# The normalised x made on GpSimd, and four buffers for the one-hot tables

### What does this kernel compute?

```python
def _gin_agg(h, src, dst, eps, n_nodes):
    agg = jax.ops.segment_sum(h[src], dst, num_segments=n_nodes)
    return (1.0 + eps) * h + agg
...
    h = _gin_agg(x, src, dst, eps1, n)        # x here is layernorm(x)
    h = jax.nn.relu(h @ W1a + b1a)
    h = jax.nn.relu(h @ W1b + b1b)
    h = _gin_agg(h, src, dst, eps2, n)
    h = jax.nn.relu(h @ W2a + b2a)
    out = h @ W2b + b2b
...
    x = x + _L0_gnn_ref(_layernorm(x, axis=-1), edge_index, ...)
    x = x + _L0_ffn_ref(_layernorm(x, axis=-1)[None], ...)[0]   # top 2 of 8 experts, gelu between two products
```

### What was edited?

GpSimd now does all three operations on a tile of x, one tile behind the other, as soon as the row statistics are there: it normalises tile t, rounds tile t-1 and takes the rest of tile t-2. ScalarE does none of them. The tables of the one-hot groups have four buffers (`TB = 4`) in place of two, each a tile of its own; they lie partly over the tables that are dead by then (`edge_*`, `from_c`, `in_c`, `begun`). VectorE now waits for the group of four before, and the loops of VectorE and TensorE have four groups a turn in place of two. The number of groups stays 88.

```diff
--- before.py
+++ after.py
@@ -18,6 +18,7 @@
 DT = 16
 NB = 8
 IG = 7
+TB = 4
 SG = 5
 BW = 4
 UB = 3
@@ -43,7 +44,7 @@
     CLAST = CHUNKS - (CB - 1) * P
     ATILES = NP // DT
     ITEMS = CHUNKS + ATILES - 1
-    IGROUPS = -(-ITEMS // (2 * IG)) * 2
+    IGROUPS = -(-ITEMS // (TB * IG)) * TB
     IPAD = IGROUPS * IG
     MC = TILES * DT
 
@@ -61,7 +62,7 @@
     RW = D + 1
     assert H == 512 and D == 256 and E == 8 and TAIL > 0 and CTAIL > 0 and CFULL == CHUNKS - 1
     assert TILES == QG * SG and BLKS * BW - TILES == BW - 1 and SLAST == P and MC <= 512
-    assert CB == 4 and CLAST == 32 and ITEMS < IPAD and IGROUPS % 2 == 0 and IPAD <= 1024
+    assert CB == 4 and CLAST == 32 and ITEMS < IPAD and IGROUPS % TB == 0 and IPAD <= 1024
     assert ATILES % 8 == 0 and NB * 512 == 4096 and IG + 1 == 8 and (SW // DT) % 2 == 0
 
     with ExitStack() as ctx:
@@ -128,10 +129,10 @@
 
 
         o = 0
-        pick_m = at(o, "pick_m", [P, 2, IG, MC], F16)
+        pick_m = [at(o + h * IG * MC * 2, f"pick_m{h}", [P, IG, MC], F16) for h in range(TB)]
+        pick_s = [at(o + h * IG * P * 2 + TB * IG * MC * 2, f"pick_s{h}", [P, P, IG], F16) for h in range(TB)]
+
         o += 2 * IG * MC * 2
-        pick_s = at(o, "pick_s", [P, 2, P, IG], F16)
-        o += 2 * IG * P * 2
         edge_k, edge_h, edge_l = (at(o + k * CB * P * 2, f"edge_{c}", [P, CB, P], F16) for k, c in enumerate("khl"))
         o += 3 * CB * P * 2
         from_c = at(o, "from_c", [P, CB, IPAD], F16)
@@ -140,6 +141,7 @@
         o += CB * IPAD * 2
         begun = at(o, "begun", [P, CB, ATILES], F16)
         o += CB * ATILES * 2
+        o = max(o, TB * IG * (MC + P) * 2)
         item_h = at(o, "item_h", [P, IPAD], F16)
         o += IPAD * 2 + 16
         col_h = at(o, "col_h", [P, MC], F16)
@@ -447,12 +449,27 @@
                                base=0, pattern=[[1, P]], channel_multiplier=-1).then_inc(consts, 1)
             pool.iota(col_g[:, :, :], [[1, P], [0, IG]], base=0, channel_multiplier=0, **f32).then_inc(consts, 1)
 
+            def norm(t):
+                pool.tensor_scalar(xp_f[:, t, 1, :], xp_f[:, t, 1, :], ln[:, 4, t:t + 1], ln[:, 5, t:t + 1],
+                                   ALU.mult, ALU.add).then_inc(xn_made, 1)
+
+            def round_x(t):
+                pool.wait_ge(xn_made, t + 1)
+                pool.tensor_copy(xp[:, t, 0, :], xp_f[:, t, 1, :]).then_inc(xn_hi, 1)
+
             def split_x(t):
                 pool.wait_ge(xn_hi, t + 1)
                 pool.tensor_tensor(xp[:, t, 1, :], xp_f[:, t, 1, :], xp[:, t, 0, :].bitcast(F32), ALU.subtract).then_inc(xp_made, 1)
 
-            for t in range(TILES):
-                split_x(t)
+
+            pool.wait_ge(rstd_made, 1)
+            for t in range(TILES + 2):
+                if t < TILES:
+                    norm(t)
+                if 1 <= t <= TILES:
+                    round_x(t - 1)
+                if t >= 2:
+                    split_x(t - 2)
 
             for t in range(DIRECT, FULL):
                 j = staged_slot(t) % 2
@@ -528,7 +545,6 @@
             act.activation(ln[:, 1, :], ln[:, 0, :], ACT.Sqrt).then_inc(root_made, 1)
 
 
-
             end_of = [act.alloc_register(f"end_of{k}") for k in range(4)]
             end = act.alloc_register("end")
 
@@ -537,20 +553,11 @@
 
             def clear(p):
                 act.copy(pair(p), zero[:, :].rearrange("p (a b) -> p a b", a=1).to_broadcast([P, 2, MC])).then_inc(bank_free, 1)
-
-            def norm(t):
-                act.activation(xp_f[:, t, 1, :], xp_f[:, t, 1, :], ACT.Identity,
-                               bias=ln[:, 5, t:t + 1], scale=ln[:, 4, t:t + 1]).then_inc(xn_made, 1)
-
-            def round_x(t):
-                act.wait_ge(xn_made, t + 1)
-                act.copy(xp[:, t, 0, :], xp_f[:, t, 1, :]).then_inc(xn_hi, 1)
 
             act.wait_ge(tables_made, 2)
             act.wait_ge(cols_read, 2)
             for p in range(NB // 2):
                 clear(p)
-            act.wait_ge(rstd_made, 1)
             for p in range(ATILES // 2):
                 if p % 4 == 0:
                     act.load(end_of, ends[0:1, p:p + 4])
@@ -564,10 +571,6 @@
                 if p + NB // 2 < ATILES // 2:
                     act.wait_ge(evac, p + 1)
                     clear(p)
-                if p % 4 == 0 and p // 4 < TILES:
-                    norm(p // 4)
-                if p % 4 == 2 and p // 4 < TILES:
-                    round_x(p // 4)
 
             def take_sums(b):
                 act.wait_ge(ring_used, group_of(0, b, QG))
@@ -679,16 +682,16 @@
             reg = [pe.alloc_register(f"item{k}") for k in range(IG + 1)]
             turn = pe.alloc_register("turn")
             pe.wait_ge(tables_made, 2)
-            with pe.Fori(0, IGROUPS // 2) as n:
-                for h in range(2):
+            with pe.Fori(0, IGROUPS // TB) as n:
+                for h in range(TB):
                     for k in range(0, IG + 1, 4):
-                        pe.load(reg[k:k + 4], table[0:1, ds(n * 2 + h, 1), k:k + 4].rearrange("p g k -> p (g k)"))
+                        pe.load(reg[k:k + 4], table[0:1, ds(n * TB + h, 1), k:k + 4].rearrange("p g k -> p (g k)"))
                     pe.reg_alu(turn, reg[IG], 1, ALU.max)
                     pe.wait_ge(bank_free, pe.snap(turn, min_val=1, max_val=ATILES // 2))
-                    pe.wait_ge(onehots, n * 2 + (h + 1))
+                    pe.wait_ge(onehots, n * TB + (h + 1))
                     for k in range(IG):
                         off = pe.snap(reg[k], min_val=0, max_val=(NB - 1) * 512)
-                        pe.matmul(psum[:, ds(off, MC)], pick_s[:, h, :, k], pick_m[:, h, k, :], start=False, stop=False,
+                        pe.matmul(psum[:, ds(off, MC)], pick_s[h][:, :, k], pick_m[h][:, k, :], start=False, stop=False,
                                   skip_group_check=True).then_inc(items_done, 1)
 
             def sums(L, b, q):
@@ -971,21 +974,21 @@
 
             def onehot_group(i, h):
 
-                v.tensor_tensor(pick_s[:, h, :, :],
+                v.tensor_tensor(pick_s[h][:, :, :],
                                 src_low[:, ds(i, IG)].rearrange("p (a k) -> p a k", a=1).to_broadcast([P, P, IG]),
                                 col_g[:, :, :], ALU.is_equal)
                 for k in range(IG):
-                    ins = v.tensor_scalar(pick_m[:, h, k, :], col_h[:, :], key[:, ds(i + k, 1)], None, ALU.is_equal)
+                    ins = v.tensor_scalar(pick_m[h][:, k, :], col_h[:, :], key[:, ds(i + k, 1)], None, ALU.is_equal)
                 ins.then_inc(onehots, 1)
 
             v.wait_ge(consts, 20)
             v.wait_ge(cols_read, 2)
-            for h in range(2):
+            for h in range(TB):
                 onehot_group(h * IG, h)
-            with v.Fori(1, IGROUPS // 2) as n:
-                for h in range(2):
-                    v.wait_ge(items_done, n * (2 * IG) + (h - 1) * IG)
-                    onehot_group(n * (2 * IG) + h * IG, h)
+            with v.Fori(1, IGROUPS // TB) as n:
+                for h in range(TB):
+                    v.wait_ge(items_done, n * (TB * IG) + (h - TB + 1) * IG)
+                    onehot_group(n * (TB * IG) + h * IG, h)
 
             v.wait_ge(weights_in, 16 * NWEIGHTS)
             then(v.tensor_scalar(scale[:, :], scale[:, :], 1.0, None, ALU.add))
```

### What did one profiled run look like?

How to read it: one execution, slowest core, us unless ns; L and a number is a source line. 1 busy time by engine, 2 the same in 40 slices (tenths; PEclk the granted TensorE clock), 3 DMA queues, 4 the chain that set the end, 5 groups by cost and what they waited for, 6 DMA issues and landing times.

```text
span 1323.9 us, 18910 instructions
## 1 busy us (share of the span) xinstructions
PE 1140.8 (86%) x5370; PEld 848.8 (64%) x5371; DVE 455.5 (34%) x1607; ACT 352.0 (27%) x669; POOL 194.1 (15%) x178
## 2 busy tenths in 40 slices
PE   3566666549999999999999999999999925999996
PEld 0333333317565656656587788888888924999995
DVE  7988888841010101010102312221222251333331
ACT  0777777740111111111110010000000002443342
POOL 2001110110000000000003010202021030344443
PEclk9887887868999999999999999999999956999998
DMA  7224424456342324333187244444243183444442
GB/s 214 99 124 173 198 111 186 198 209 221 116 156 83 119 84 155 111 135 104 54 323 246 80 160 142 151 135 151 96 151 96 45 300 105 65 73 67 68 71 30
DMA packets 76081, 178.93 MB, mean 135 GB/s; under 512 B 12450, under 2 KB 51307, under 8 KB 74373
## 3 DMA queue, kind: packets, MB, share of 16 engines
q1 hardware_dynamic: 63446, 159.72, 34.5%
q0 software_dynamic: 12144, 18.61, 7.1%
q10 hardware_dynamic: 447, 0.00, 0.0%
HBM read 114.37 MB, written 64.61 MB: 135 GB/s over the span
## 4 chain that ended last, share of the span: by engine, by line
PE 74%; DVE 8%; DMA 5%; issue 5%; ACT 3%; SPq 2%; DVEq 1%; POOL 1%; POOLq 0%; ACTq 0%
PE psum L709 34%; PE psum L738 7%; PE psum L728 7%; PE psum L846 6%; PE psum L857 6%; PE psum L691 5%; DVE pick_m L978 5%; PE psum L775 3%; PE psum L720 3%; DMA out_dram<-yb,dest_i 3%; ACT strip L562 2%; PE psum L712 1%; SPq L393 1%; DMA ring<-a_d 1%; ACT psum L539 1%
## 5 line engine op out<-in xcount | busy, mean ns | idle before, releaser
L709 PE MATMUL psum<-ring,gp 128*128 128x512 f32 (+1 forms) x1400 | 325.6, 384 | 2.4 <-DVE diag_lo L1004 1.9
L709 PEld LDWEIGHTS psum<-ring,gp 128*128 128x128 f32 x1400 | 248.4, 189 | 49.8 <-issue 2.8
L691 PE MATMUL psum<-pick_m,pick_s 128*128 128x400 f16 x616 | 161.1, 419 | 95.5 <-DVE pick_m L978 46.1
L691 PEld LDWEIGHTS psum<-pick_m,pick_s 128*128 128x128 f16 x616 | 84.6, 139 | 171.5 <-issue 161.2
L709 PE MATMUL psum<-ring,xp 128*128 128x512 f32 (+1 forms) x700 | 175.1, 399 | 18.3 <-DVE diag_lo L1004 18.3
L978 DVE TENSOR_SCALAR pick_m<-col_h,key 128x400 f16<-128x400 f16 x616 | 159.8, 329 | 0.0
L709 PEld LDWEIGHTS psum<-ring,xp 128*128 128x128 f32 x700 | 126.2, 191 | 52.4 <-issue 29.5
L846 PEld LDWEIGHTS psum<-xbT,w_now 128*128 128x128 f32 x864 | 106.9, 195 | 4.8 <-ACT xbT L628 2.2
L846 PE MATMUL psum<-xbT,w_now 128*128 128x128 f32 x864 | 107.6, 279 | 1.4 <-DVE w_now L1169 0.9
L489 POOL DMA_INDIRECT out_dram<-yb,dest_i x54 | 86.7, 1606 | 140.3 <-DMA out_dram<-yb,dest_i 94.5
L1001 DVE SCALAR_TENSOR_TENSOR diag_f<-ident,scale,ring 128x128 f32<-128x128 f32 x50 | 25.2, 504 | 225.8 <-DMA ring<-a_d 224.7
(11 more groups left out here) (176 smaller groups left out, 827.6 us busy)
## 6 DMA issues: line engine op xcount, KB each, us to landing
ring<-a_d SPq DMA_DIRECT2D x60, 1280.0 KB, 5.7
a_d<-strip SPq DMA_DIRECT2D x12, 3200.0 KB, 9.0
we<-in_L_ffn_W_dram SPq DMA_DIRECT2D x2, 4096.0 KB, 23.7
xb<-rows_d SPq DMA_DIRECT2D x54, 128.5 KB, 2.1
g_d<-g_st POOLq DMA_DIRECT2D x11, 512.0 KB, 3.3
ring<-a_d SPq DMA_DIRECT2D x10, 320.0 KB, 3.3
xp_f<-in_x_dram SPq DMA_DIRECT2D x1, 3072.0 KB
xs<-in_x_dram SPq DMA_DIRECT2D x1, 3072.0 KB
```

The lines of the kernel that those rows point to most:

```text
L691: pe.matmul(psum[:, ds(off, MC)], pick_s[:, h, :, k], pick_m[:, h, k, :], start=False, stop=False, skip_group_check=True).then_inc(items_d ...
L709: mm = pe.matmul(to[:, 0:w], of, moving, start=(s == 0 and k == 0), stop=last and not mine)
```

### How long did it take before?

| what | value |
|---|---|
| time, median of 3 runs | 1320.42 us (1318.79 to 1321.47) |
| the profiled execution | 1325.81 us, span 1323.9 us |
| TensorE busy | 1140.8 us (86%) |
| VectorE busy | 455.5 us (34%) |
| ScalarE busy | 352.0 us (27%) |
| GpSimd busy | 194.1 us (15%) |
| ScalarE, copies of pairs to the strips (L562), 100 | 82.2 us |
| ScalarE, clears of pairs (L539), 100 | 82.6 us |
| TensorE, products of the build (L691), 616 | 161.1 us busy, 95.5 us idle before them |

### What was predicted before the run?

The prediction took VectorE to set the pace of the adjacency build. 28 us of its waiting removed less 18 us for GpSimd's new operations saved about 10 us of 1320, giving 1310 us, range 1298 to 1325.

### Faster or slower?

The kernel needs nearly the same time, 0.15% more.

The changed kernel takes 1323.07 us (median of 18 runs, 1320.23 to 1325.79) against 1321.09 us before (18 runs, 1318.79 to 1323.32): ratio 1.0015, interval 1.0009 to 1.0021. It is slower by 2 us, where 10 us less were forecast. The profiled execution of before, at 1325.81 us, lay 4 to 5 us above the median of its kernel; that of after took 1322.35 us, so their spans stand the other way round than the medians: in these two executions the last pair was copied at 280.9 us in the changed kernel and at 283.8 us in the one before. In which stage the 2 us of the medians lie no run shows.

The account below looks back on a forecast made before the run.

Parts of the forecast that it names:

- 28 less 18: In the adjacency build: 28 us of VectorE's waiting removed, less 18 us for GpSimd's new operations, about 10 us saved.
- four buffers remove 28 of the 32.9 us that VectorE waits: In the adjacency build: VectorE's 32.9 us wait for TensorE to leave a buffer falls to 5 us.
- GpSimd's term: In the adjacency build: 50 new GpSimd operations add 0.3 to 0.44 us of VectorE each, 15 to 22 us.
- The strongest way to the other side: In the build: packed GpSimd operations hold VectorE 0.7 us each, adding 35 us against 28, giving 1327 us; no own chance.
- What leaves ScalarE: The work on x taken from ScalarE was not on the path and buys little by itself.

### Why was the prediction wrong?

**The cause of the outcome.** The change joins two things that cancel. With the four buffers alone (and four groups a turn, x as before) the kernel took 1310.4 us against 1321.7 us, 11.2 us less; with GpSimd's work alone it took 1333.1 us, 11.4 us more; with both, 1323.1 us against 1321.1 us. The sum of the two is 0 and the measured effect is 2 us, so neither helps nor spoils the other by much. The 1323 us lie inside the stated 1298 to 1325 us, but not for the reasons given: the sum behind it was 28 less 18, and the runs have 11 less 11.

**The step that failed: four buffers remove 28 of the 32.9 us that VectorE waits, since TensorE "falls behind for only a group or two at a time and then catches up".** The prediction took VectorE for the engine that sets the pace, and gave TensorE's group no price. A group costs TensorE the time until the next one starts, not its 1.39 us of products. That is 2.12 us with no DMA running and 2.5 us where a turn of the loop ends, 2.2 us in the mean of four, as long as VectorE's 2.22 us; and it is 3.3 us, at a turn's end 3.8 us, while a strip is stored. So TensorE does not catch up: over the last 76 groups of the changed kernel it took 2.56 us a group. Where VectorE is the faster of the two, more buffers only let it run ahead and then wait; its wait fell to 14.0 us with the buffers alone and to 18.9 us in the changed kernel, not to 5 us. The buffers gave 11 us, and by the timeline they do it by carrying VectorE over the two or three slow groups beside each store. That the stores are the reason why TensorE is late is shown: with a fifth of each strip stored, VectorE's wait was 0.0 us and the last pair was copied at 259.2 us in place of 280.9 us. That it is neither the products nor the clock is shown too: with a quarter of the columns in each product TensorE's groups started at the same microseconds (146.22, 149.53 us), and the build ended at 280.6 us. The loop with four groups a turn gives nothing by itself: with two buffers and four groups a turn the kernel took 1322.7 us against 1322.2 us. Whether the four buffers would give their 11 us with two groups a turn, where a turn's end comes at every second group, stays open.

**What is slow in TensorE's start.** Before the products of a group TensorE loads eight registers (the banks' offsets, and the pair that must be clear) from a table in SBUF, in two loads. In the changed kernel's trace one such load takes 0.33 us with no DMA running and 0.93 us while a strip is stored, so the two take 1.2 us more, and that is the whole of what a store adds to the step. They are not hidden behind the products: with both loads made twice and all used, the step grew from 2.12 to 2.90 us, and beside a store from 3.31 to 5.30 us; the kernel took 1386.0 us. The Trainium skill, in "SBUF — State Buffer", section "SBUF: two separate sides", says that engine ports and DMA ports are apart, and that a DMA cannot slow an engine's access. For the products this fits: seven of them took 1.39 us with no DMA (at 107.94 us) and 1.39 us beside a store (at 113.36 us). The loads to an engine's registers got slower beside the store, and the measurement decides. By which path these loads go no run here shows.

**GpSimd's term: 50 new operations cost VectorE 0.3 to 0.44 us each, 15 to 22 us.** The mechanism was right, the size too large, and the place was not thought of. Packed without a gap, the operations cost 0.26 us each: six fall in one group, which takes 3.79 us in place of 2.22 us, and VectorE was busy 9 us more in all. In the changed kernel they all fall on the first 12 groups, from 39.6 to 85.3 us, which makes these 19 us longer than at VectorE's own pace (12 times 1.57); the 13th group starts at 85.3 us, against 71.0 us in the kernel before. Behind that stretch TensorE's pace left nothing to win back: from the start of the 13th group to that of the last it took 192.7 us, and 193.3 us in the kernel with the buffers alone. With two buffers the 9 us of busy time became 11.4 us of the kernel's time, and VectorE's wait stayed at 35.1 us. Whether part of such a cost would vanish in VectorE's waits if the operations were spread over the build, as the 25 subtractions were, was not run. The Trainium skill, in "SBUF — State Buffer", section "Who interferes with whom", says that GpSimd and a VectorE operation in a two-port mode hold a shared pair of ports by turns and never together. The trace does not settle it. VectorE's records and GpSimd's each fill the whole of the 3.79 us, so either the records have waits in them or the two ran together; all that is measured is that a group took 1.57 us more beside six operations.

**The strongest way to the other side** was named as GpSimd's operations at 0.7 us each. It did not occur. The time came out slower because the gain was small (11 us for 28), not because the cost was large (11 us for 18).

**What leaves ScalarE** was said to be worth little, and the numbers fit: with GpSimd's work alone ScalarE only waited more before its copies, 92.4 us against 61.4 us, and the kernel was slower. It was not tried apart from GpSimd's new work.

### What carries over to other kernels?

The cost of a group to an engine is read from start to start in a stretch where its inputs lie ready, not from its busy time: 1.39 us of products stood for 2.12 to 3.3 us here, and a waiting engine behind such a one is helped by buffers only as far as the other's pace varies. A change that joins two moves is to be tried one at a time: here 11 us were gained and lost again. Work moved to GpSimd beside VectorE may be better spread over the stretches in which VectorE waits than packed at the start; this was not tried.

### What did the runs show of the hardware?

- A load of four registers from SBUF on TensorE's queue took 0.33 us, and 0.93 us while a store from SBUF to DRAM ran at 410 GB/s. Two more of them in each group made the step 0.78 us longer, and 1.99 us longer beside a store.
- 128x256 operations on GpSimd (normalise, round, subtract), packed without a gap beside VectorE's one-hot tables, cost VectorE 0.26 us each: 3.79 us a group with six of them, 2.22 us without.
- TensorE's step of 2.12 us was the same with products of 1.39 us at the full clock and with a quarter of the columns (1.06 us), and the step of 3.3 us beside a store was the same with 2.54 us of products (the 1.2 GHz level, granted clock 0.70 from 146 to 154 us) and with a quarter of the columns at a granted clock of 1.00.
- A second load to registers that nobody reads did not reach the compiled program (176 loads in the trace, as without it); with both copies used there were 352.
